# A graph attention kernel: half of one quad's probabilities are turned on VectorE and regrouped by DMA

### What is the reference?

```python
# x (8, 1024, 256), adj (8, 1024, 1024), float32; 8 heads of depth 32
q = (x @ Wq.T + bq).reshape(b, n, H, DK).transpose(0, 2, 1, 3)
k = (x @ Wk.T + bk).reshape(b, n, H, DK).transpose(0, 2, 1, 3)
v = (x @ Wv.T + bv).reshape(b, n, H, DK).transpose(0, 2, 1, 3)
logits = jnp.einsum('bhqd,bhkd->bhqk', q, k) / np.sqrt(DK)
logits = logits + jnp.log(jnp.clip(adj, ADJ_MIN, None))[:, None, :, :]
attn = jax.nn.softmax(logits, axis=-1)
out = jnp.einsum('bhqk,bhkd->bhqd', attn, v)
out = out.transpose(0, 2, 1, 3).reshape(b, n, d) @ Wo.T + bo
return _layer_norm(x + out, gamma, beta)
```

### What was edited?

Two heads of the second quad, 4 and 5, are no longer transposed by TensorE. For each of their four units in a pair, VectorE transposes the 128x1024 probabilities in blocks of 32x32 into a new tile `turned_probs`. This leaves blocks of one key group in the wrong partitions, and 16 transfers per pair, of 32 partitions and 4 KB each (128 KB), place them in `probs_T[1]`. The product with the values reads these two heads in a new order of queries. VectorE copies the first half of only four units now (4, 5, 11, 12), and ScalarE all other halves of the twelve straight units.

The 16 units run in a new order, with the turned ones in steps 0, 3, 6 and 9. The products of a quad, the projections, the inverses and the output projections stand in new steps. Channels of keys and queries are stored by depth, so that keys are loaded by three transfers for two heads (1 MB in all) and queries by four and two transfers a pair. The adjacency has three shared tiles in place of four, its log is taken in place, and x_hi and x_lo have one buffer in the loop instead of two, with `x_raw` loaded earlier.

```diff
-LOG_STEPS = (11, 14)
+LOG_NEXT_STEP = 12
+LOG_STEP = 1
+ADJ_SLOTS = 3
...
-PV_STEPS = {1: (0,), 2: (1,), 3: (2,), 4: (3, 4), 5: (5,), 6: (6,), 7: (7,)}
-INV_STEP = 5
-OUT_STEP = 10
...
-PROJ_STEPS = (6, 8, 15)
...
+QUARTER = P // 2
+ORDER = ((4, 0), (0, 0), (1, 0), (5, 0), (2, 0), (0, 1), (4, 1), (1, 1),
+         (2, 1), (5, 1), (3, 0), (3, 1), (6, 0), (7, 0), (6, 1), (7, 1))
+TURNED_HEADS = (4, 5)
+TURNED_UNITS = QT * len(TURNED_HEADS)
+EARLY = 6
+QUAD_FIRST = (0, 12)
+KEYS_FIRST = (1, 4, 0, 12)
+QUAD_LAST = (11, 15)
+SECOND_TILE = 5
+PV_PREV = {2: (0, 1, 2, 3, 4), 5: (5, 6), 7: (7,)}
+PV_CUR = {12: (0, 1, 2), 13: (3, 4), 14: (5, 6, 7)}
+INV_STEPS = (14, 4)
+NORM_STEPS = (0, 8)
+OUT_STEPS = (9, 9)
+PROJ_STEPS = (0, 6, 9)
...
+VECTOR_TAKES_A = (4, 5, 11, 12)
...
-SCALAR_TAKES_A = (0, 7, 9)
...
+def evacuator(item):
+    return "vector" if item[0] == "a" and item[1] in VECTOR_TAKES_A else "scalar"
...
-            def load_k(i, b):
-                for gr in range(GROUPS):
-                    row = K_PART[gr] * D + 2 * i * DK
-                    sp.dma_start(k_stack[gr * DK:(gr + 1) * DK, 2 * i:2 * i + 2, :].bitcast(F32),
-                                 k_dram[row:row + 2 * DK, bass.ds(b * N, N)]
-                                 .rearrange("(h d) t -> d h t", h=2)).then_inc(k_loaded[i], 16)
-            def load_q(q, g):
-                for gr in range(GROUPS):
-                    row = Q_PART[gr] * D + q * P
-                    sp.dma_start(q_stack[q][gr * DK:(gr + 1) * DK, :, :].bitcast(F32),
-                                 q_dram[row:row + P, bass.ds(g * PAIR, PAIR)]
-                                 .rearrange("(h d) t -> d h t", h=QH)).then_inc(q_loaded[q], 16)
+            def load_k(heads, b):
+                first, count = 2 * heads, 2
+                rows = (k_dram[first // QH * 2 * P:(first // QH + 1) * 2 * P, b * N:(b + 1) * N]
+                        .rearrange("(p h) t -> p h t", h=QH)[:, first % QH:first % QH + count, :])
+                stack = k_stack[:, first:first + count, :].bitcast(F32)
+                sp.dma_start(stack[0:QUARTER], rows).then_inc(k_loaded[heads], 16)
+                sp.dma_start(stack[QUARTER:QUARTER + DK], rows[DK:2 * DK]).then_inc(k_loaded[heads], 16)
+                sp.dma_start(stack[QUARTER + DK:P], rows[0:DK]).then_inc(k_loaded[heads], 16)
+            def q_rows(quad, g):
+                return (q_dram[quad * 2 * P:(quad + 1) * 2 * P, g * PAIR:(g + 1) * PAIR]
+                        .rearrange("(p h) t -> p h t", h=QH))
+            def load_q_early(g):
+                for half in (slice(0, QUARTER), slice(QUARTER, P)):
+                    sp.dma_start(q_early[half, QH:EARLY, :].bitcast(F32),
+                                 q_rows(1, g)[:, 0:EARLY - QH, :]).then_inc(q_loaded[0], 16)
+                    sp.dma_start(q_early[half, 0:QH, :].bitcast(F32), q_rows(0, g)).then_inc(q_loaded[0], 16)
+            def load_q_late(g):
+                for half in (slice(0, QUARTER), slice(QUARTER, P)):
+                    sp.dma_start(q_late[half].bitcast(F32), q_rows(1, g)[:, EARLY - QH:, :]).then_inc(q_loaded[1], 16)
...
+            def regroup(g, i):
+                if i == 0:
+                    if g > 0:
+                        sp.wait_ge(pv_done, QUADS * g)
+                    sp.wait_ge(turned_ready, TURNED_UNITS * (g + 1))
+                placed = probs_T[1][:, 0:len(TURNED_HEADS)].rearrange("p h k q -> p (h k q)").rearrange(
+                    "p (i n) -> p i n", i=GROUPS)
+                for gr in range(GROUPS):
+                    sp.dma_start(placed[gr * DK:(gr + 1) * DK, i, :],
+                                 turned_probs[i * DK:(i + 1) * DK, gr].rearrange("p h k t r -> p (h k t r)")
+                                 ).then_inc(regrouped, 16)
...
+                if has_next:
+                    sp.wait_ge(scores_ready, UNITS * g + QUAD_LAST[0] + 1)
+                    load_q_early(g + 1)
+                    if last_of_batch:
+                        load_k(1, b + 1)
+                regroup(g, 0)
+                regroup(g, 1)
+                if 2 * g + 3 < QT * PAIRS:
+                    sp.wait_ge(logits_ready, UNITS * g + 14)
+                    load_adj(2 * g + 3)
+                regroup(g, 2)
+                regroup(g, 3)
+                if projecting:
+                    store_projection(g, b, i, 2)
                 if has_prev:
                     sp.wait_ge(resid_ready, QT * g)
                 sp.dma_start(x_bo[:], x_rows[bass.ds(g * PAIR, PAIR), :]
                              .rearrange("(s p) d -> p s d", p=P)).then_inc(x_loaded, 16)
+                if 2 * g + 4 < QT * PAIRS:
+                    sp.wait_ge(logits_ready, UNITS * g + UNITS)
+                    load_adj(2 * g + 4)
                 if has_next:
                     sp.wait_ge(scores_ready, UNITS * g + UNITS)
-                    load_q(1, g + 1)
+                    load_q_late(g + 1)
                     if last_of_batch:
                         load_k(3, b + 1)
...
+                    if quad == 1:
+                        pe.wait_ge(regrouped, REGROUPS * (g + 1))
...
+                    if quad * QH + hh in TURNED_HEADS:
+                        probs = probs_T[quad][:, 0:len(TURNED_HEADS)].rearrange("p h k q -> p (h k q)").rearrange(
+                            "p (i h k t r) -> p h k t i r", i=GROUPS, h=len(TURNED_HEADS), k=KT, t=QT)[:, hh, kt]
+                    else:
+                        probs = probs_T[quad][:, hh, kt, :]
                     mm = nc.tensor.matmul(attn[hh * DK:(hh + 1) * DK, 0:PAIR],
                                           v_sb[:, quad, kt, hh * DK:(hh + 1) * DK],
-                                          probs_T[quad][:, hh, kt, :], start=(kt == 0), stop=(kt == KT - 1))
+                                          probs, start=(kt == 0), stop=(kt == KT - 1))
...
+                    if has_cur and not turned(j):
                         pe.wait_ge(probs_ready, UNITS * g + j + 1)
-                        free(("a", j))
+                        ring_free(g, ("a", j))
                         transposes(g, j, 0)
-                    for kt in PV_STEPS.get(j % HALF, ()):
-                        if j < HALF and has_prev:
+                    if has_prev:
+                        for kt in PV_PREV.get(j, ()):
                             values(g - 1, b - 1 if i == 0 else b, 1, kt)
...
+            def turn(g, j):
+                head, t = unit(j)
+                dve.wait_ge(probs_ready, UNITS * g + j + 1)
+                if j == 0 and g > 0:
+                    dve.wait_ge(regrouped, REGROUPS * g)
+                nc.vector.transpose(turned_probs[:, :, TURNED_HEADS.index(head), :, t, :].rearrange("p g k r -> p k g r"),
+                                    neg_logits[j % LSLOTS][:].rearrange("p (k g r) -> p k g r", k=KT, g=GROUPS)
+                                    ).then_inc(turned_ready, 1)
...
+                            if not turned(j) and evacuator(use) == "vector":
+                                dve.wait_ge(half_b_ready if half else half_a_ready, straight_units(g, j))
+                                nc.vector.tensor_copy(probs_T[head // QH][:, head % QH, half * HK:(half + 1) * HK, t * P:(t + 1) * P],
+                                                      ring[bank_of(g, use)][:, :].rearrange("p (k q) -> p k q", k=HK)
...
+                        if turned(j):
+                            turn(g, j)
...
+    def by_depth(w):
+        return np.reshape(np.transpose(np.reshape(w, (-1, DC, QH, DK)), (0, 1, 3, 2)), (-1, D))
```

More of the change, by code:

```diff
@@ L55 @@
+EARLY = 6
[9 more added lines that the diff above has]
+PROJ_STEPS = (0, 6, 9)
 OUTS_PAIR = len(PROJ_STEPS)
-SPLIT_STEP = 3
+SPLIT_STEP = 12
 assert OUTS_PAIR * PPB == OUTS * HALVES
-RING = 3
[L63 to L72, removed]
@@ L73 @@
-STATS_STEPS = (12, 13)
-assert len(USES) % RING == 0 and (USES.index(("out", 1)) - USES.index(("out", 0))) == RING
-SCALAR_TAKES_A = (0, 7, 9)
[L79 to L96, removed]
@@ L99, in bank_of, with unit, quad_of, turned @@
-def bank_of(use):
-    return USES.index(use) % RING
+RESID_STEPS = (9, 10)
+STATS_STEPS = (10, 13)
+VECTOR_TAKES_A = (4, 5, 11, 12)
+def unit(j):
+    return ORDER[j]
+def quad_of(j):
+    return ORDER[j][0] // QH
+def turned(j):
+    return unit(j)[0] in TURNED_HEADS
+RING = 3
+def bank_uses(g):
+    has_prev, has_cur, projecting = g > 0, g < PAIRS, g < PAIRS - PPB
+    order = []
+    for j in range(UNITS):
+        if has_cur and not turned(j):
+            order.append(("a", j))
+        if j == INV_STEPS[1] and has_prev:
+            order.append(("inv", 1))
+        if j == INV_STEPS[0] and has_cur:
+            order.append(("inv", 0))
+        if has_prev:
+            order += [("out", t) for t in range(QT) if OUT_STEPS[t] == j]
+        if j in PROJ_STEPS and projecting:
+            order.append(("proj", PROJ_STEPS.index(j)))
+        if has_cur and not turned(j):
+            order.append(("b", j))
```

(118 more changed lines are left out.)

190 lines of the change are left out of this document (91 added, 99 removed).

### Where does the old version spend its time?

The page is one execution under the profiler, slowest core; times in us unless marked ns, Lnnn a source line. Parts: engine busy times, 40 slices in busy tenths (PEclk is TensorE's granted clock), DMA queues, the critical chain, the costliest instruction groups (busy, mean ns, idle before and its releaser), DMA issues.

```text
span 1293.8 us, 26904 instructions
## 1 busy us (share of the span) xinstructions
PE 1258.2 (97%) x10368; PEld 881.2 (68%) x10368; DVE 1033.0 (80%) x1876; ACT 1056.8 (82%) x1844; POOL 433.1 (33%) x359
## 2 busy tenths in 40 slices
PE   5899999999999999999999999999999999999996
PEld 5667677666767667667676776767677676666663
DVE  4788888888787888878888788888878888788883
ACT  3788888888888888888888888888888888888983
POOL 1223123443233442243442234432334422334424
PEclk9799999999999999999999999999999999999999
DMA  8833384334742367423663327543366333742210
GB/s 269 235 105 116 112 200 155 115 106 146 209 144 82 123 165 201 132 96 110 183 193 123 107 94 203 163 133 118 101 178 188 115 107 117 194 123 81 83 34 25
DMA packets 119741, 177.39 MB, mean 137 GB/s; under 512 B 10560, under 2 KB 82752, under 8 KB 119616
## 3 DMA queue, kind: packets, MB, share of 16 engines
q1 hardware_dynamic: 119616, 175.68, 46.1%
HBM read 126.36 MB, written 49.28 MB: 136 GB/s over the span
## 4 chain that ended last, share of the span: by engine, by line
PE 94%; DVE 2%; DMA 1%; ACT 1%; SPq 1%; POOL 0%; issue 0%; POOLq 0%; ACTq 0%; DVEq 0%
PE ring L495 37%; PE attn L515 22%; PE score L459 18%; PE ring L402 7%; PE ring L534 5%; PE ring L413 3%; PE ring L525 2%; DVE proj_out L724 1%; ACT proj_out L622 1%; PE proj L402 1%; DMA k_stack<-k_parts 1%; DMA k_parts<-k_out 0%; DMA x_raw<-xT 0%; SPq L252 0%; DVE neg_logits L752 0%
## 5 line engine op out<-in xcount | busy, mean ns | idle before, releaser
L495 PE MATMUL ring<-ident,neg_logits 128*128 128x128 f32 x4096 | 627.0, 277 | 5.8 <-DVE proj_out L724 4.6
L752 DVE CUSTOM_DVE_ANT_0 neg_logits<-score,log_adj 128x1024 f32<-128x1024 f32 x512 | 620.6, 1214 | 10.0 <-PE score L459 8.9
L639 ACT ACTIVATE neg_logits<-neg_logits,neg_max 128x1024 f32<-128x1024 f32 x512 | 591.8, 1156 | 36.4 <-DVE neg_max L752 28.4
L495 PEld LDWEIGHTS ring<-ident,neg_logits 128*128 128x128 f32 x4096 | 483.7, 141 | 202.2 <-issue 70.8
L690 ACT COPY probs_T<-ring 128x512 f32<-128x512 f32 x608 | 344.7, 585 | 116.3 <-PE ring L495 108.6
L807 DVE COPY probs_T<-ring 128x512 f32<-128x512 f32 x416 | 287.3, 691 | 160.5 <-PE ring L495 152.2
L459 PE MATMUL score<-k_stack,q_stack 128*128 128x512 f32 x1024 | 366.4, 439 | 10.1 <-DMA q_stack<-q_parts 8.3
L515 PE MATMUL attn<-probs_T,v_sb 128*32 128x256 f32 x4096 | 312.9, 389 | 0.7 <-ACT probs_T L690 0.7
L853 POOL TENSOR_SCALAR adj_in<-adj_in 128x1024 f32<-128x1024 f32 x64 | 177.2, 2783 | 42.3 <-DMA adj_in<-adj 42.3
L892 POOL TENSOR_TENSOR x_bo<-x_bo,bo_row 128x512 f32<-128x512 f32 x32 | 41.0, 1280 | 411.7 <-DMA x_bo<-x 411.7
L459 PEld LDWEIGHTS score<-k_stack,q_stack 128*128 128x128 f32 x1024 | 155.7, 192 | 13.2 <-issue 8.9
(11 more groups left out here) (56 smaller groups left out, 757.7 us busy)
## 6 DMA issues: line engine op xcount, KB each, us to landing
adj_in<-adj SPq DMA_DIRECT2D x64, 512.0 KB, 4.5
k_stack<-k_parts SPq DMA_DIRECT2D x128, 256.0 KB, 5.1
q_stack<-q_parts SPq DMA_DIRECT2D x256, 128.0 KB, 2.9
k_parts<-proj_out SPq DMA_DIRECT2D x28, 512.0 KB, 2.7
q_parts<-proj_out SPq DMA_DIRECT2D x28, 512.0 KB, 2.7
x_raw<-xT SPq DMA_DIRECT2D x16, 512.0 KB, 4.2
x_bo<-x SPq DMA_DIRECT2D x32, 256.0 KB, 2.9
out<-normed SPq DMA_DIRECT2D x32, 256.0 KB, 2.9
```

Source lines behind the costliest of these rows:

```text
L495: mm = nc.tensor.transpose(bank[:, k * P:(k + 1) * P], neg_logits[j % LSLOTS][:, kt * P:(kt + 1) * P], ident[:])
L639: nc.scalar.activation(neg_logits[j % LSLOTS][:], neg_logits[j % LSLOTS][:], ACT.Exp, bias=neg_max[j % LSLOTS][:], scale=-1.0, accum_out=r ...
L752: nc.vector.tensor_tensor_reduce(neg_logits[j % LSLOTS][:], score[j % 2][:], log_adj[t][:], -1.0, NEVER, ALU.add, ALU.min, neg_max[j % LSL ...
```

### How fast was the old version?

| | before |
|---|---|
| median of three runs | 1297.4 us (1296.77 to 1297.98) |
| profiled execution | 1295.61 us, span 1293.8 us |
| granted TensorE clock, mean | 0.991 of full speed |
| TensorE busy | 1258.2 us, 97% |
| ScalarE busy | 1056.8 us, 82% |
| VectorE busy | 1033.0 us, 80% |
| GpSimd busy | 433.1 us, 33% |
| DMA | 177.39 MB, mean 137 GB/s |

### What did the forecast say?

TensorE was taken to bound the loop before and after. Removing 120 us of transposes gave about 1178 us; uneven steps and emptied banks added 20 to 40 us, boundaries a few, for 1215 us, range 1180 to 1270 us.

### Did it help?

The edit saved 1.0% of the run time.

The changed kernel takes 1281.99 us (median of four runs, 1279.14 to 1288.78) against 1297.09 us for the kernel before: ratio 0.990, 95% interval 0.986 to 0.993. It is faster by 15 us, where 82 us had been forecast, and lies 12 us above the stated range.

A forecast was written before the change was run, and what follows sets the result against it.

The forecast's parts named there:

- the direction: Whole kernel: it would become faster, with a chance of 0.90, against 0.02 for the same and 0.08 for slower.
- the price of a turn: VectorE's 32x32 transpose of one unit's 128x1024 probabilities: estimated at 1.2 us each, from the nearest pass over 128x1024.
- ScalarE's load: ScalarE in each pair: 20 copies instead of 19, of 0.585 us, bringing it to 33.6 us.
- the work removed: TensorE's transposes of probabilities: 32 fewer a pair, 1,024 in all, 120 us, all on the path.
- a few microseconds of waiting at boundaries: Seven batch boundaries, where a 1 MB key load joins the regroupings: a few microseconds of waiting, little elsewhere.
- what the uneven steps cost: Steps within each pair, ScalarE longer in the first nine: 0.5 to 1.5 us a pair, 20 to 40 us in all.
- some more for emptied banks: Waits for emptied banks within each pair: an unsized addition, counted within the 20 to 40 us in all.
- The rival named in it: Every pair: regroupings land late, VectorE stalls 4 us or more before step 0, TensorE's clock falls; about 1320 us, slower 0.08.

### Why was the prediction wrong?

**The result in one sentence.** Taking 1,024 transposes from TensorE was to free 120 us, and the kernel gained only 15 us (1297.09 to 1281.99 us), because two other parts of the same change gave about 93 us back: the data that the DMA engines must bring at a batch boundary (49 to 52 us) and three banks filled in one step (43.5 us, measured with the key loads cut).

**Right: the direction, the price of a turn and ScalarE's load.** The prediction put a turn at 1.2 us from the nearest pass over 128x1024; it measured 1.24 us. VectorE was to come to about 31 us a pair and measured 30.8 us, ScalarE to 33.6 us and measured 32.9 us.

The Trainium skill ("VectorE: DVE Perf Modes", "The three transpose paths") says that VectorE transposes only in 32x32 blocks. The trace agrees as far as it goes: each turn is followed by transfers that put whole groups of 32 partitions in place. The duration given there is for another shape and type, so the trace's 1.24 us stands.

**Too small, to the kernel's favour: the work removed.** The prediction put it at 120 us and the end without other losses at 1178 us. TensorE's busy time fell by 127.6 us, from 1258.2 to 1130.6 us, although much of what is left ran at the lower clock; with the key loads cut to 1/16 of their bytes and the second output projection one step later it is 1101.3 us, 156.9 us less than before. About 35 us of this come, by an estimate from the chains, from the products with the values, which the prediction left unchanged. Before, they stood between the transposes mostly eight at a time, 0.57 us for eight; now 24 take 1.43 us and 40 take 2.3 us in a row, which makes 7.7 us a pair instead of 8.8. So 1178 us was no floor. That the fastest run, at 1189.07 us, came near it is in part luck: more work was gone than was counted, and TensorE still stood idle for 83.5 us there, against 35.6 us before.

**The step that failed first: "a few microseconds of waiting at boundaries".** This is the main cause. The prediction let one key load of 1 MB join the 2 MB of regroupings, and compared a mean need of 180 GB/s with a mean of 150 GB/s that a boundary stretch had shown. It didn't add up the whole boundary, nor ask what rate the engines reach when full. Before, the keys of two heads were loaded each time four units were done, and each load had twelve units until its use. In the new order of units the two tiles of a head stand far apart: the keys of heads 0 and 1 come free after unit 7, of 4 and 5 after unit 9, of 2 and 3 after unit 11, and all are needed again by unit 4. So three key loads, 3 MB, with 0.8 MB of queries, 0.5 to 1 MB of adjacency and 2 MB of regroupings fall into one stretch, and stores, values and the last key load with them. There 8.96 MB ran in 36 us with the 16 DMA engines full throughout (101% by the profile's count), at 249 GB/s. The first turn of the next pair waited 5.8 to 7.1 us for the last regrouping, 43.8 us over seven boundaries. TensorE's next scores wait for the score addition that stands behind the turn, and with each stall its granted clock stood at the lower level, 1.2 GHz, for 7 to 10 us; such a pair took 44 us instead of 39.

The runs show it from both sides. With the key loads cut to 1/16 of their bytes the kernel took 1232.62 us, with the regroupings cut to 1/8 it took 1229.74 us, both with every transfer still issued. Each alone takes 49 to 52 us off the 1281.99 us. With all bytes kept and one key load moved behind the regroupings it took 1280.0 us: the wait went from the turn to the scores, where 40.0 us were spent waiting for keys. It is the amount of data before one deadline, not its order and not the issuing. In the profiled executions the cut key loads took off 54.0 us: 43.4 us in which TensorE no longer stood idle, and 10.6 us of busy time, the part of the clock.

**The step that failed second: what the uneven steps cost.** The prediction allowed 20 to 40 us, most of it for ScalarE falling behind in the first nine steps and "some more for emptied banks". The size was not far off, but the weights were. ScalarE, busy 91% of the time in the fastest run (73.16 of 80 us), did not set the pace; it did more work per time there than in the slower kernel. Step 9 puts both output projections and a projection of the next batch into the only three banks there are. VectorE works in order: its first residual, which empties a bank, stands behind its pass over the projection, which waits for ScalarE's, and the second stands behind a score addition of 1.2 us. TensorE stood 1.6 and then 0.8 us there. Moving the second output projection to step 10 took the kernel with the cut key loads from 1232.62 to 1189.07 us. Emptying the first bank of the output projections ahead of the projection's in VectorE's order, without moving any work of TensorE, took it to 1218.21 us, 14.4 us less. Of the 48.2 us between the profiled executions with and without the spread projections, 18.7 us are busy time, which fits the higher clock (0.973 to 0.987 as a mean): these short waits too were followed by the lower clock at times. The kernel before had the two output projections in steps 10 and 11 and the projections in 6, 8 and 15; the new step numbers stood in the diff, and the prediction passed over them.

**The rival named in it**, an end of about 1320 us, had the right mechanism: regroupings queued behind loads that land late, VectorE stalled in step 0 and a lower clock. But it was put into every pair. The wait came at the seven boundaries; in the other pairs it was 1.0 us at most, in four places.

**What stays open.** The two losses were not removed together with all data kept, so 1189 us is not shown to be reachable by a kernel that computes everything. The start grew by 4.0 us to the first pair (35.9 to 39.9 us), which no run took apart, nor the rest of the 47.9 us that TensorE stands idle in the fastest run beyond the kernel before. The split between idle time and clock is read from one execution of each kernel. The scatter of the changed kernel (1279 to 1289 us) is wider than that of the runs without the boundary stall.

### What carries over to other kernels?

When a change puts transfers on the path between engines, add up all the data that has its deadline at the same point, in the worst pair and not in the mean, and set it against the rate of a stretch in which the engines are full. A new order of units also moves when each input buffer comes free: write down the window from last use to next use for each. And when work is moved off the engine that sets the pace, look for the step in which its outputs fill every buffer of a ring, as that step waits for whatever stands ahead of the emptying in another engine's order, however idle that engine is on average.

### What did the runs show of the hardware that was not expected?

- With the DMA engines full, each transfer took longer to land: a regrouping of 128 KB landed 4.3 us after its issue as a median over the program, and 10.8 us at a boundary with 249 GB/s in flight.
- Reading the two turned heads in runs of 32 elements cost TensorE nothing that shows: eight products that include these heads took 0.57 us in the stream, as eight took in the kernel before, and sixteen 1.00 us in both.
- The same products cost less in longer runs: 0.071 us each in groups of eight, 0.057 us in groups of forty.
- Sixteen regroupings, issued in a row with one load among them, cost SyncE 10 us (0.6 us each), yet with their bytes cut to 1/8 the stall was gone.
